# Attention on TensorE: four groups of scores and four of values in turn, values two groups behind

## The diff under test

`LAG` goes from 4 to 2, and TensorE's loop takes four groups at a time: scores of four groups (still three ahead), then values of four groups, of which the first lies two behind. Nothing else is changed: the same matmuls, buffers and waits.

```diff
-LAG = 4
-assert NGR % NPB == 0 and NGR % NSB == 0
+LAG = 2
+CYCLE = 4
+assert NGR % NPB == 0 and NGR % NSB == 0 and NGR % CYCLE == 0
...
                 def body(u, first, last):
-                    for i in range(0, NGR, 2):
-
-
-                        for k in range(i, i + 2):
+                    for i in range(0, NGR, CYCLE):
+                        for k in range(i, i + CYCLE):
                             if k + NSB < NGR:
                                 scores(u, k + NSB)
                             elif not last:
                                 scores(u + 1, k + NSB - NGR)
-                        for k in range(i, i + 2):
+                        for k in range(i, i + CYCLE):
                             if k >= LAG:
                                 values(u, k - LAG)
                             elif not first:
                                 values(u - 1, NGR + k - LAG)
```

## The computation

```python
x = x + layernorm(attn(layernorm(x)))     # x: 2 x 2048 x 256
x = x + layernorm(ffn(layernorm(x)))      # 256 -> 1024 -> 1024 -> 1024 -> 256

def attn(x):
    q, k, v = x @ Wq, x @ Wk, x @ Wv      # 16 heads of 16
    q, k = rope(rmsnorm(q)), rope(rmsnorm(k))
    p = softmax(causal(q @ k.T / 4))
    return (p @ v) @ Wo
```

## Baseline

| | before |
|---|---|
| median of three runs | 1395.69 us |
| the profiled execution's own time | 1397.56 us |
| its span in the trace | 1395.8 us |
| TensorE matmul busy | 1323.1 us (95%) |
| ScalarE busy | 754.4 us (54%) |
| ScalarE's exponentials, 576 of them | 505.8 us busy, 9.3 us idle before them |
| mean granted TensorE clock | 0.977 of full speed |

### Profiler output for the unedited kernel

How to read it: one execution, slowest core, us unless ns; L and a number is a source line. 1 busy time by engine, 2 the same in 40 slices (tenths; PEclk the granted TensorE clock), 3 DMA queues, 4 the chain that set the end, 5 groups by cost and what they waited for, 6 DMA issues and landing times. The chain is left out here.

```text
span 1395.8 us, 25169 instructions
## 1 busy us (share of the span) xinstructions
PE 1323.1 (95%) x7554; PEld 829.7 (59%) x7554; DVE 740.0 (53%) x1340; ACT 754.4 (54%) x1019; POOL 201.1 (14%) x394
## 2 busy tenths in 40 slices
PE   5996699999999999999499999999999999999996
PEld 3664233333333333333388888888888888888885
DVE  5986035446374534343673573845628466383633
ACT  3765599999999999999231221312213122231311
POOL 2675122222231313221000000000000000000000
PEclk9998699999999999999799999999999999999999
DMA  5467324343433223320210010100101001010000
GB/s 147 151 203 230 112 63 136 111 122 102 131 99 116 78 89 98 91 78 5 61 53 0 1 46 0 45 0 0 45 0 45 0 7 38 0 45 0 0 16 17
DMA packets 72220, 90.19 MB, mean 65 GB/s; under 512 B 17120, under 2 KB 49504, under 8 KB 70752
## 3 DMA queue, kind: packets, MB, share of 16 engines
q1 hardware_dynamic: 71088, 88.16, 21.2%
q10 hardware_dynamic: 1072, 1.31, 0.3%
HBM read 62.16 MB, written 27.26 MB: 64 GB/s over the span
## 5 line engine op out<-in xcount | busy, mean ns | idle before, releaser
L989 ACT ACTIVATE probs<-p_sc 128x1024 f32<-128x1024 f32 (+1 forms) x576 | 505.8, 1024 | 9.3 <-PE p_sc L1009 6.5
L1028 PE MATMUL p_o<-probs,V 128*32 128x512 f32 (+3 forms) x2560 | 326.4, 542 | 0.0
L1009 PEld LDWEIGHTS p_sc<-QT,KT 64*128 64x128 f32 x1280 | 113.2, 187 | 254.4 <-ACT probs L989 224.7
L1009 PE MATMUL p_sc<-QT,KT 64*128 64x512 f32 (+3 forms) x1280 | 226.9, 423 | 20.2 <-ACTq L982 15.8
L1476 ACT ACTIVATE temp<-bank,S_scales 128x512 f32<-128x512 f32 x128 | 86.6, 688 | 293.4 <-PE bank L1402 291.0
L1402 PE MATMUL bank<-ha_s,Wr 128*128 128x512 f32 x1024 | 240.6, 396 | 0.0
L1402 PE MATMUL bank<-hb_s,Wr 128*128 128x512 f32 x1024 | 240.2, 395 | 0.0
L1402 PEld LDWEIGHTS bank<-ha_s,Wr 128*128 128x128 f32 x1024 | 192.9, 188 | 44.8
L1402 PEld LDWEIGHTS bank<-hb_s,Wr 128*128 128x128 f32 x1024 | 192.1, 188 | 45.0
L1078 DVE COPY o_sb<-p_o 128x512 f32<-128x512 f32 x32 | 22.0, 688 | 287.7 <-PE p_o L1028 287.7
L947 POOL TENSOR_SCALAR_AFFINE_SELECT probs<-probs 128x256 f32<-128x256 f32 (+1 forms) x288 | 112.2, 408 | 393.3 <-ACT probs L989 385.6
(11 more groups left out here) (98 smaller groups left out, 898.5 us busy)
## 6 DMA issues: line engine op xcount, KB each, us to landing
QT<-qk_parts SPq DMA_DIRECT2D x256, 64.0 KB, 2.3
KT<-qk_parts SPq DMA_DIRECT2D x256, 64.0 KB, 2.2
staged<-wffn SPq DMA_DIRECT2D x11, 1024.0 KB, 4.8
qk_parts<-hi SPq DMA_DIRECT2D x32, 256.0 KB, 2.4
qk_parts<-lo SPq DMA_DIRECT2D x32, 256.0 KB, 2.7
X<-x SPq DMA_DIRECT2D x4, 1024.0 KB, 7.6
attn_t<-o_norm SPq DMA_DIRECT2D x128, 32.0 KB, 1.6
at_in<-attn_t SPq DMA_DIRECT2D x8, 512.0 KB, 3.7
```

What stands on the lines that cost most here:

```text
L989: nc.scalar.activation(probs[i % NPB][:, 0:n], p_s[i % NSB][:, 0:n], ACT.Exp).then_inc(probs_ready, 1)
L1009: ins = pe.matmul(p_s[i % NSB][:, n * QW + c:n * QW + c + w], KT[rows, h // 2, kb * P:(kb + 1) * P], QT[rows, h // 2, qt * QW + q0:qt * QW ...
L1028: ins = pe.matmul(p_o[order % 2][h * STRIP:(h + 1) * STRIP, q0:q0 + w], V[:, kb, h, :], probs[i % NPB][:, n * QW + c:n * QW + c + w], star ...
```

## Measured

| | before | after |
|---|---|---|
| median | 1395.70 us (4 runs, 1394.15 to 1397.92) | 1453.24 us (4 runs, 1452.19 to 1453.88) |
| the profiled execution's own time | 1397.56 us | 1453.88 us |
| its span | 1395.8 us | 1452.1 us |
| ScalarE's exponentials: busy + idle before them | 505.8 + 9.3 us | 515.4 + 56.3 us |

A forecast was written before the change was run, and what follows sets the result against it. ScalarE was taken to set attention's pace, starved each turn by TensorE's values: 144 x 4.0 = 576 us, +21 us diagonal, -6 us short exponentials, 591 us against 515, +76 us. Predicted 1470 us, range 1436 to 1494 us.

The forecast's parts named there:

- The direction and the cause: Attention: slower, chance 0.93; four groups of values keep TensorE from scores, three score buffers can't hide it, ScalarE idles every turn.
- The 1.24 us from the exponential's start to the scores that wait for it: Attention turn: the fourth group of scores is released 1.24 us after the exponential's start (502.31 against 501.07).
- The last term of the sum: End of an attention turn: after the values, the next scores need some 0.5 us until ScalarE can read them.
- the prediction's sum: Attention: 1.24 + 0.43 + 1.85 + 0.5 = 4.0 us per turn, 144 turns, 591 us with corrections; 1472 us in all.
- The diagonal: Attention's diagonal: one pair of values holds TensorE 1.65 us instead of 0.99, once in each of 32 query blocks: +21 us.
- The 0.43 and 1.85 us for the change to values and for four groups of them: Attention turn: values follow the released scores 0.43 us later; four groups of values hold TensorE about 1.85 us.
- The turns with a short exponential in the gating place: Attention: in 16 turns the gating exponential is a short one, -6 us.
- The rival, that TensorE is the limit and four and four stream better: Attention: no gap opens and the 9.3 us of idle time vanish, about 1388 us; chance of faster 0.05.

## Looking back

### Why the prediction was right, with one term too long

**The direction and the cause.** The main cause is that TensorE, in program order, stays with four groups of values for 1.86 us while only three buffers of scores feed ScalarE, so ScalarE runs dry once per turn: four exponentials take 3.90 us in a turn of full groups where it needs 3.62. The kernel went from 1395.70 to 1453.24 us. ScalarE's idle time before the exponentials went from 9.3 to 56.3 us, 47.2 us of it put down to scores, and its busy time by 9.6 us, as an exponential that starts after a gap no longer overlaps the one ahead. Three runs carry it. With two groups of values out of four left out in 88 of the 144 turns (and one group in 8 more), and the order of all else kept, full turns fell back to ScalarE's own 3.62 us and the kernel to 1422.37 us. With two buffers of scores instead of three a turn took 4.82 us and the kernel 1608.16. With six and six instead of four and four a turn of six took 6.59 us and the kernel 1538.42. No run has more than three buffers of scores.

**The 1.24 us from the exponential's start to the scores that wait for it: this is the step that missed.** It was read before the change, between 501.07 and 502.31, and carried over unchanged. The exponential at 501.07 was a long one: 1.18 us, with the scores 0.05 us after its end. In the kernel before, the exponentials stand in long rows without a gap, their starts 0.90 us apart, and in such a row each takes some 0.012 us longer from start to end than the one ahead, up to 1.19 us. In the changed kernel a gap breaks the row in every turn, none takes over 1.07 us, and the one that gates the turn took 1.03. From the timelines, 501.5 to 501.9 us of the kernel before, then 523.4 to 523.9 us of the changed one:

```profile
501.07 1.18 ACT L989 ACTIVATE probs<-p_sc 128x1024 f32<-128x1024 f32 x1
523.10 1.03 ACT L990 ACTIVATE probs<-p_sc 128x1024 f32<-128x1024 f32 x1 [0.78 <-PE p_sc L1010]
```

So the scores follow 1.08 us after its start. That the exponential at 501.07 started while the one ahead was still running doesn't explain the difference by itself: with turns of four and values four behind, the one at 525.20 started so too, and its scores came 1.08 us later (timeline of that kernel, 526 to 526.5 us):

```profile
525.20 1.95 ACT L990 ACTIVATE probs<-p_sc 128x1024 f32<-128x1024 f32 x2
526.28 0.19 PEld L1010 LDWEIGHTS p_sc<-QT,KT 64*128 64x128 f32 x2 [0.73 <-ACT probs L990]
```

Why exponentials grow longer in an unbroken row stays open. The last term of the sum, 0.5 us until ScalarE can read the new scores, was 0.54. So the turn is 3.90 us and not 4.0: 144 x 0.1 = 14 us of the 19 us between the prediction's sum (1472 us, put down as 1470) and the result (1453). The diagonal below is most of the rest. The Trainium skill, "ScalarE: Activation LUTs", under "What ACT_TABLE_LOAD costs", says that back-to-back activations overlap by about 93 ns. The traces agree in kind, with more: in the changed kernel rows of 1.02 to 1.04 us whose starts are 0.90 to 0.92 us apart overlap by some 0.12 us, and the exponential of 1.18 us above overlapped the next by 0.28 us.

**The 0.43 and 1.85 us for the change to values and for four groups of them.** They measured 0.42 and 1.86 us. Two groups took 0.99 us before, so four take less than twice that, as the prediction had it.

**The diagonal.** The prediction put 0.65 us more on one turn in each of the 32 blocks of queries. Its values do cost 0.65 us more per turn (2.51 us against 1.86), but only three turns of a unit show it in their full length (4.55 us), not four: 24 x 0.65 = 16 us instead of the 21 us forecast. The turns with a short exponential in the gating place took 3.48 to 3.51 us, 0.4 less each, as forecast (-6 us). The eight first turns of a unit are 0.2 us short of 3.90, another -1.5 us. Sum: 144 x 3.90 + 16 - 6 - 1.5 = 570 us, and between the starts of the first exponential and the last the trace has 571.

**The rival, that TensorE is the limit and four and four stream better.** TensorE's matmuls were busy 510.6 of 515 us in the attention stage before, which looks like a full engine. They did stream better: scores and values are busy 218.2 and 294.0 us after, 226.9 and 326.4 before. The page of the kernel before has it in these lines:

```profile
L1028 PE MATMUL p_o<-probs,V 128*32 128x512 f32 (+3 forms) x2560 | 326.4, 542 | 0.0
L1009 PE MATMUL p_sc<-QT,KT 64*128 64x512 f32 (+3 forms) x1280 | 226.9, 423 | 20.2 <-ACTq L982 15.8
```

The kernel still got slower, so this time wasn't what bound. The Trainium skill, "Perfetto Trace Analysis", in its opening note, calls matmul busy time a bad metric for judging how close a kernel is to its roofline, because matmuls are pipelined. This case bears that out: the busy time of these two groups fell by 41 us in sum, and the kernel took 57.5 us more.

**What the prediction left out: the lag.** Alone it does nothing: with turns of two and values two groups behind the kernel took 1396.55 us. But with turns of four and the old lag of four it took 1520.41 us, since then ScalarE waits for the first of the four groups of values, which frees one of nine buffers of probabilities (111.0 us of its 118.0 us idle). With a lag of three it took 1453.94 us. The smaller lag kept the loss at 57.5 us. The prediction's sum was silent on it and on the buffers of probabilities, and it was luck that this ring did not set the turn at a lag of two.

That more buffers of probabilities would bring the lag of four back to 1453 us wasn't tried.

### What to carry to other kernels

When one engine works in program order for two consumers, follow the chain from the instruction that frees the last buffer, through the whole burst of other work, to the first refill; compare it with what the fed engine does on that many buffers plus one. Here 3.90 us stood against 3.62. For two and two the same sum gives 1.24 + 0.42 + 0.99 + 0.54 = 3.2 us, some 0.4 us to spare. By this sum longer bursts need more buffers, and the fewer switches they bring don't pay for a wait. Count every ring that the burst crosses: with turns of four, scores (three) bound at lags of two and three, probabilities (nine) at four. Where one turn holds two waits, as with turns of six, the longer one in the profile isn't always the one that sets the turn: see which ends last. Three buffers of scores take six PSUM banks here and the outputs two. The Trainium skill, "PSUM — Partial Sum Buffer", under "Specifications (TRN2)", gives eight banks per partition, which leaves no place for a fourth buffer of scores; no run here shows that number.

### What the runs showed of the hardware

In this case some schedules that leave TensorE waiting longer lost its clock too. By the windows of the kernel with two buffers of scores (us; busy time of each engine; PEclk; DMA share; GB/s):

```profile
530.00:548.00 18.00, 13.12 (x94) 3.95 (x86) 0.00 (x0) 13.85 (x15) 0.00 (x0) 1.00 0.28 91
548.00:566.00 18.00, 14.26 (x99) 5.28 (x101) 8.85 (x7) 12.55 (x15) 3.71 (x10) 0.91 0.24 66
```

TensorE was busy 13.12 of 18 us at the full clock, and then the mean granted clock fell to 0.91: part of that stretch ran at 1.2 GHz instead of 2.4, with values of 3.60 us instead of 1.92. The changed kernel, from 520 to 560 us, was busy 33.49 of 40 us and kept the full clock, as in all its attention stage after the first 166 us of the span:

```profile
520.00:560.00 40.00, 33.49 (x266) 12.75 (x264) 14.73 (x10) 36.52 (x41) 3.67 (x10) 1.00 0.30 85
```

The Trainium skill, "TensorE: Matmul & The Clock Gate", under "What's actually happening", lists two states, 1.2 and 2.4 GHz, set by how busy the engine has been; the traces agree, with records at 0.5 and at 1.0 of the full clock and none between. So the cost of a gap wasn't linear here: at 0.27 us per turn it was only the gap, and at 1.2 us in each turn of 4.82 some 33 us of slower matmuls came on top. Which gaps do it stays open. The kernel with a part of its values left out had three such stretches, and the one with turns of two and a lag of two had one (at 238 us, in its profiled execution), though its time was that of the kernel before.
